# Code bias added by VectorE with the minimum, scaled scores kept in SBUF, and scores of two pixel halves as 64-row tiles

## The diff under test

The score of a tile is now the sum of three products, high by high, high by low and low by high, each contracted over 64 rows; the two pixel halves (rows 0 to 63 and 64 to 127) are two tiles in different PSUM banks, and both are read where they lie, with no placed copies. The bias of the codes isn't a row of the product any more: a matmul spreads it over all partitions once per image, and VectorE adds it, scales, and takes the minimum in one operation, whose 32-bit output goes to SBUF. ScalarE reads that instead of the PSUM bank. The scores wait for VectorE's operation of three rounds before, and GpSimd's split for the scores. Changed semaphore counts and some of the set-up are left out here.

```diff
-        negsharp = sb("negsharp", [P, 3, 2])
+        negsharp = sb("negsharp", [P, 8, 2])
...
@@ -146,11 +146,12 @@
         R1h = R1[:, 0:8192].bitcast(F16)
         XH = [R1h[:, 1024 * u:1024 * (u + 1)] for u in range(2)]
         XL = [R1h[:, 2048 + 1024 * u:3072 + 1024 * u] for u in range(2)]
-        HQ = [[R1h[:, 4096 + 2048 * u + 1024 * q:5120 + 2048 * u + 1024 * q] for q in range(2)] for u in range(2)]
-        LQ = [[R1h[:, 8192 + 2048 * u + 1024 * q:9216 + 2048 * u + 1024 * q] for q in range(2)] for u in range(2)]
 
         OTw = [R1[:, 6144 + 512 * i:6656 + 512 * i] for i in range(4)]
-        sharp = [SCR[:, 2816 + 256 * i:3072 + 256 * i].bitcast(F16) for i in range(16)]
+        sharp = [R1[:, 2048 + 512 * i:2560 + 512 * i] if i < 8 else SCR[:, 2816 + 512 * (i - 8):3328 + 512 * (i - 8)]
+                 for i in range(16)]
+        shift_rows = SCR[:, 6912:7040]
+        code_bias = SCR[:, 7040:7552]
         XN = [SCR[:, 1024 * u:1024 * (u + 1)] for u in range(2)]
 
         OH = [[SCR[:, 2048 + 256 * i + P * t:2048 + 256 * i + P * (t + 1)] for t in range(2)] for i in range(3)]
...
@@ -405,28 +404,6 @@
                 barrier(sp, b, 4)
 
 
-                def place(n, u, first):
-                    if not first:
-                        sp.wait_ge(s_sc, (n - 1) * 16)
-                        past(sp)
-                    sp.wait_ge(s_xh, n + 1)
-                    for q in range(2):
-                        rows = slice(C * q, C * q + C)
-                        sp.dma_start(HQ[u][q][0:C, :], XH[u][rows, :]).then_inc(s_hl[u], 16)
-                        sp.dma_start(LQ[u][q][C:P, :], XH[u][rows, :]).then_inc(s_hl[u], 16)
-                    sp.wait_ge(s_xl, n + 1)
-                    for q in range(2):
-                        rows = slice(C * q, C * q + C)
-                        sp.dma_start(LQ[u][q][0:C, :], XL[u][rows, :]).then_inc(s_hl[u], 16)
-
-                sp.wait_ge(s_pad, 2 * b + 1)
-                past(sp)
-                place(b * 32, 0, True)
-                place(b * 32 + 1, 1, True)
-                with sp.Fori(0, 15) as i:
-                    for u in range(2):
-                        n = b * 32 + 2 * i + u
-                        place(n + 2, u, False)
                 barrier(sp, b, 5)
 
                 halves_of(None if last else b + 1, b)
@@ -729,35 +706,39 @@
 
                 stats(2)
 
-                pe.wait_ge(s_bias, 2 * b + 1)
-                pe.matmul(bank(6)[C:C + 1, :], nbh[:], cq[:], start=True, stop=True).then_inc(s_cb, 1)
+                pe.wait_ge(s_bias, 2 * b + 2)
+                past(pe)
+                pe.matmul(bank(6), shift_rows, cq[:], start=True, stop=True).then_inc(s_cb, 1)
 
                 def scores(k):
 
                     c, h = k // 8, k % 8
-                    px, q, hh = h // 4, h // 2 % 2, h % 2
+                    pix = slice(h * P, (h + 1) * P)
                     if h == 0:
-                        pe.wait_ge(s_hl[c % 2], 96 * (b * 16 + c // 2 + 1))
+                        pe.wait_ge(s_xh, b * 32 + c + 1)
+                        pe.wait_ge(s_xl, b * 32 + c + 1)
+                        past(pe)
+                    if k >= 3:
+                        pe.wait_ge(s_mxs, b * 512 + 2 * (k - 3) + 2)
+                    for i, (left, table) in enumerate(((XH, score_hi), (XH, score_lo), (XL, score_hi))):
+                        for q in range(2):
+                            rows = slice(C * q, C * q + C)
+                            t = pe.matmul(bank(2 * (k % 3) + q), left[c % 2][rows, pix], table[rows, :],
+                                          start=i == 0, stop=i == 2)
+                            if i == 2:
+                                t.then_inc(s_sc, 1)
+
+                def turn_one_hots(k):
+
+                    pe.wait_ge(s_oh, b * 512 + 2 * k + 2)
+                    if k % 2 == 0:
+                        if k:
+                            pe.wait_ge(s_tc, b * 128 + k // 2)
+                        else:
+                            pe.wait_ge(s_cb, 2 * b + 2)
                         past(pe)
                     for t2 in range(2):
-                        pix = slice(px * 512 + (2 * hh + t2) * P, px * 512 + (2 * hh + t2 + 1) * P)
-                        dst = bank(2 * (k % 3) + t2)
-                        if k >= 3:
-                            pe.wait_ge(s_oh, b * 512 + 2 * (k - 3) + t2 + 1)
-                        pe.matmul(dst, LQ[c % 2][q][:, pix], code_low[:], start=True, stop=False)
-                        if k == 0 and t2 == 0:
-                            pe.wait_ge(s_bias, 2 * b + 2)
-                        pe.matmul(dst, HQ[c % 2][q][0:97, pix], code_top[0:97, :], start=False,
-                                  stop=True).then_inc(s_sc, 1)
-
-                def turn_one_hots(k):
-
-                    pe.wait_ge(s_oh, b * 512 + 2 * k + 2)
-                    if k % 2 == 0 and k:
-                        pe.wait_ge(s_tc, b * 128 + k // 2)
-                        past(pe)
-                    for t2 in range(2):
-                        at = (2 * (k % 2) + t2) * P
+                        at = (2 * t2 + k % 2) * P
                         t = pe.transpose(bank(6)[:, at:at + P], OH[k % 3][t2], id32[:])
                     t.then_inc(s_oht, 1)
 
@@ -770,8 +751,9 @@
                         past(pe)
                     for table in (code_hi, code_lo):
                         for q in range(2):
-                            ot = OTw[(2 * j + q) % 4].bitcast(F8).rearrange("p (n e) -> p n e", e=4)
-                            t = pe.matmul(bank(7)[q * C:(q + 1) * C, :], table[:, part, :], ot[:, :, part],
+                            at = 6144 + 1024 * (j % 2)
+                            ot = R1[:, at:at + 1024].bitcast(F8).rearrange("p (g q n e) -> p g q n e", g=2, q=2, e=4)
+                            t = pe.matmul(bank(7)[q * C:(q + 1) * C, :], table[:, part, :], ot[:, :, q, :, part],
                                           start=part == 0 and table is code_hi, stop=part == 3 and table is code_lo)
                     if part == 3:
                         t.then_inc(s_cd, 1)
@@ -1001,8 +983,8 @@
                     if t2 == 0 and k >= 3:
                         act.wait_ge(s_oht, b * 256 + k - 2)
                     past(act)
-                    act.activation(OH[k % 3][t2].bitcast(F8), bank(2 * (k % 3) + t2), ACT.Exp,
-                                   bias=negsharp[:, k % 3, t2:t2 + 1], scale=SHARP, saturate=False).then_inc(s_oh, 1)
+                    act.activation(OH[k % 3][t2].bitcast(F8), sharp[(2 * k + t2) % 16], ACT.Exp,
+                                   bias=negsharp[:, k % 8, t2:t2 + 1], scale=-1.0, saturate=False).then_inc(s_oh, 1)
 
                 def copy_turned(g):
                     act.wait_ge(s_oht, b * 256 + 2 * g + 2)
...
-            dve.tensor_copy(code_top[0:C, :], cq[0:C, :])
-            dve.tensor_copy(code_low[0:C, :], cq[0:C, :]).then_inc(s_prep, 1)
-            dve.tensor_copy(hi16, cq[:]).then_inc(s_prep, 1)
+            dve.tensor_copy(score_hi[:], cq[:]).then_inc(s_prep, 1)
...
-            dve.tensor_tensor(code_low[C:P, :], cq[C:P, :], hi16[C:P, :], ALU.subtract)
+            dve.tensor_tensor(score_lo[:], cq[:], score_hi[:], ALU.subtract).then_inc(s_prep, 1)
...
@@ -1370,27 +1350,26 @@
 
                 stats(2)
 
-                dve.tensor_copy(nbh[0:C, :], nb[0:C, :]).then_inc(s_bias, 1)
+                dve.tensor_copy(shift_rows[0:C, :], wide(nb[0:C, :], P)).then_inc(s_bias, 1)
+                dve.tensor_copy(shift_rows[C:P, :], wide(nbh[C:P, :], P)).then_inc(s_bias, 1)
                 for u in range(2):
                     dve.wait_ge(s_xh, b * 32 + u + 1)
                     dve.scalar_tensor_tensor(XL[u], X[:, u * 1024:(u + 1) * 1024], rs, XH[u],
                                              ALU.mult, ALU.subtract).then_inc(s_xl, 1)
                     if u == 0:
                         dve.wait_ge(s_cb, 2 * b + 1)
-                        dve.tensor_copy(code_top[C:C + 1, :], bank(6)[C:C + 1, :]).then_inc(s_cb, 1)
-                        dve.wait_ge(s_cb, 2 * b + 2)
-                        dve.tensor_tensor(code_top[96:97, :], bank(6)[C:C + 1, :], code_top[C:C + 1, :],
-                                          ALU.subtract).then_inc(s_bias, 1)
+                        dve.tensor_copy(code_bias, bank(6)).then_inc(s_cb, 1)
+                dve.wait_ge(s_cb, 2 * b + 2)
+                past(dve)
 
                 def maximum(k):
+                    if k >= 8:
+                        dve.wait_ge(s_oh, b * 512 + 2 * (k - 8) + 2)
+                    dve.wait_ge(s_sc, b * 512 + 2 * k + 2)
+                    past(dve)
                     for t2 in range(2):
-                        n = 2 * k + t2
-                        dve.wait_ge(s_sc, b * 512 + n + 1)
-                        if n % 8 == 0 and n >= 16:
-                            dve.wait_ge(s_mxs, b * 512 + n - 8)
-                            past(dve)
```

(31 more changed lines are left out.)

## The computation

```python
def _nearest_indices(xf, codebook):
    d = jnp.sum(xf * xf, axis=-1, keepdims=True) - 2.0 * (xf @ codebook.T) + jnp.sum(codebook * codebook, axis=-1)
    return jnp.argmin(d, axis=-1)

def _L2_conv_ref(x, codebook):
    xf = x.reshape(-1, x.shape[-1])
    idx = _nearest_indices(xf, codebook)
    codes = codebook[idx].reshape(x.shape)
    return codes

def _gn(v, G=32, eps=1e-5):
    B_, H_, W_, C_ = v.shape
    g = v.reshape(B_, H_, W_, G, C_ // G)
    m = jnp.mean(g, axis=(1, 2, 4), keepdims=True)
    s = jnp.var(g, axis=(1, 2, 4), keepdims=True)
    return ((g - m) / jnp.sqrt(s + eps)).reshape(v.shape)

...
x = x + _L2_conv_ref(_gn(x), L2_conv_codebook)
```

## The kernel as it stood

| | value |
|---|---|
| median of three runs | 9274.84 us |
| profiled execution: its own time | 9281.76 us |
| profiled execution: its span | 9280.0 us |
| busy TensorE / VectorE / ScalarE / GpSimd | 91% / 78% / 59% / 32% |
| the same in 6400 to 6500 us, within the quantiser of one image | 100% / 97.7% / 88.1% / 42.3% |
| granted TensorE clock, run / that stretch | 0.94 / 1.00 of full |
| chain that ended last, by engine | TensorE 81%, VectorE 6%, ScalarE 4%, DMA 2% |
| scans on VectorE (L1392), 4096 | 2625.8 us, 688 ns each |
| exponentials on ScalarE (L1004), 4096 | 2474.1 us, 694 ns each |
| score matmuls (L747 and L750), 4096 each | 385 and 383 ns each |

### One profiled run, no edit

One profiled execution on the slowest core, in us unless ns is written; L12 is line 12 of the kernel. 1 busy time (PEld: TensorE's weight loads), 2 busy tenths in 40 slices (PEclk: granted clock), 3 DMA queues, 4 the chain that ended last, 5 costly groups with the idle time before them and its releaser, 6 DMA issues.

```text
span 9280.0 us, 200386 instructions
## 1 busy us (share of the span) xinstructions
PE 8423.2 (91%) x57424; PEld 4661.7 (50%) x57424; DVE 7251.2 (78%) x15959; ACT 5499.2 (59%) x9896; POOL 2935.9 (32%) x2756
## 2 busy tenths in 40 slices
PE   3789997899988998899988999899998899988999
PEld 2544455444564445644555445564455544555444
DVE  4779877797678976799767996679976798777984
ACT  2658536585366843678436783368834587355862
POOL 2324223242232422334223332224322243332420
PEclk7889999899989999899998999989999899998999
DMA  6112351123511234122441224312243122521212
GB/s 171 57 49 62 76 132 45 51 62 84 135 36 49 62 94 126 38 46 62 101 112 38 54 58 114 96 38 61 57 121 87 38 61 55 129 80 42 62 46 62
DMA packets 1178260, 683.85 MB, mean 74 GB/s; under 512 B 779520, under 2 KB 1044960, under 8 KB 1167072
## 3 DMA queue, kind: packets, MB, share of 16 engines
q1 hardware_dynamic: 1177312, 672.29, 27.8%
HBM read 295.36 MB, written 175.37 MB: 51 GB/s over the span
## 4 chain that ended last, share of the span: by engine, by line
PE 81%; DVE 6%; issue 5%; ACT 4%; DMA 2%; SPq 1%; DVEq 1%; POOL 1%; ACTq 0%; POOLq 0%
PE PS L478 22%; PE PS L774 11%; PE PS L747 11%; PE PS L750 9%; PE PS L761 5%; PE PS L707 4%; PE PS L583 3%; PE PS L457 3%; PE PS L496 2%; PE PS L466 2%; PE PS L614 2%; PE PS L566 1%; PE PS L714 1%; PE PS L656 1%; ACT PS L926 1%
## 5 line engine op out<-in xcount | busy, mean ns | idle before, releaser
L1392 DVE TENSOR_SCALAR_CACHE_REDUCE SCR<-PS 128x512 f16<-128x512 f32 x4096 | 2625.8, 688 | 46.2 <-PE PS L750 39.9
L1004 ACT ACTIVATE SCR<-PS,negsharp 128x512 fp8e4<-128x512 f32 x4096 | 2474.1, 694 | 0.1
L478 PE MATMUL PS<-R,conv_hi 128*128 128x512 f16 x6336 | 1957.7, 378 | 42.8 <-POOL R L1474 42.0
L747 PE MATMUL PS<-code_low,R 128*128 128x512 f16 x4096 | 1576.2, 385 | 44.6 <-DMA R<-R 38.3
L750 PE MATMUL PS<-code_top,R 97*128 97x512 f16 x4096 | 1569.6, 383 | 0.0
L478 PE MATMUL PS<-R,conv_lo 128*128 128x512 f16 x3168 | 1194.4, 378 | 0.0
L865 ACT ACTIVATE R<-PS 128x256 f32<-128x256 f32 x512 | 196.1, 383 | 1600.0 <-PE PS L496 1487.5
L1070 DVE BATCH_NORM_STATS2 bnst<-X 128x6 f32<-128x512 f32 x1536 | 1001.3, 685 | 50.9 <-ACT X L833 42.9
L478 PEld LDWEIGHTS PS<-R,conv_hi 128*128 128x128 f16 x6336 | 605.6, 96 | 756.2 <-issue 58.0
L1534 POOL TENSOR_TENSOR R<-X,tiny 128x1024 f16<-128x1024 f32 x240 | 454.3, 1893 | 1633.3 <-DMA R<-R 1633.3
L1012 ACT ACTIVATE R<-PS 128x512 int32<-128x512 int32 x1024 | 611.5, 597 | 403.6 <-PE PS L761 402.9
(11 more groups left out here) (180 smaller groups left out, 14473.0 us busy)
## 6 DMA issues: line engine op xcount, KB each, us to landing
R<-R SPq DMA_DIRECT2D x1536, 128.0 KB, 2.3
SCR<-x SPq DMA_DIRECT2D x512, 256.0 KB, 3.1
out<-R SPq DMA_DIRECT2D x248, 512.0 KB, 3.2
R<-mode_halves SPq DMA_DIRECT2D x48, 1024.0 KB, 4.8
SCR<-x SPq DMA_DIRECT2D x512, 64.0 KB, 2.7
row_bands<-SCR SPq DMA_DIRECT2D x120, 256.0 KB, 2.4
R<-row_bands SPq DMA_DIRECT2D x48, 512.0 KB, 7.1
SCR<-x SPq DMA_DIRECT2D x512, 32.0 KB, 2.5
```

What stands on the lines that cost most here:

```text
L478: t = pe.matmul(dst, w3[:, pr * 3 + tap, :], src[u][:, kk0 + pr:kk0 + pr + count, jj, p0:p0 + P], start=i == 0, stop=i == len(taps) - 1)
L747: pe.matmul(dst, LQ[c % 2][q][:, pix], code_low[:], start=True, stop=False)
L1004: act.activation(OH[k % 3][t2].bitcast(F8), bank(2 * (k % 3) + t2), ACT.Exp, bias=negsharp[:, k % 3, t2:t2 + 1], scale=SHARP, saturate=Fal ...
L1392: dve.tensor_scalar(sharp[n % 16], bank(2 * (k % 3) + t2), -SHARP, FAR, ALU.mult, ALU.min, accum_out=negsharp[:, k % 3, t2:t2 + 1]).then_i ...
```

## On the chip

Change in run time: -2.4%.

The changed kernel takes 9059.15 us, median of four runs (9055.81 to 9060.9), against 9277.14 us before (four runs): 218 us less, a ratio of 0.9763 with a 95% interval of 0.9746 to 0.978. The forecast was 9150, with a range from 9060 to 9450.

The account below looks back on a forecast made before the run. The prediction took VectorE to bound the quantiser after the change, with TensorE no longer limiting. About 100 us from 512 periods and 25 us from the stage's start gave 9275 - 125 = 9150 us, range 9060 to 9450.

Parts of the forecast that it names:

- TensorE and VectorE are both nearly full in the quantiser: Quantiser, about 430 us of each of eight images: VectorE needs 6.28 us of the 6.61 us period, mostly waiting for TensorE otherwise.
- The statistics step keeps VectorE for 0.70 us and the add of codes for 0.69: VectorE in the quantiser: these two make 1.39 us a period, beside eight scans of 0.61 us.
- Four of sixteen score slots fall away, 6.61 becomes at most 5.73 us, and TensorE stops limiting: TensorE in the quantiser: twelve pairs of 64-row matmuls replace sixteen full-height ones a period, saving four slots of 0.22 us.
- VectorE then sets the end, at 6.4 us a period: Quantiser: VectorE limits after the change, with 0.2 us saved in each of 512 periods, about 100 us.
- the term of 0.1 for extra waits: VectorE in the quantiser: some 0.1 us added to each period for the extra waits.
- The fused operation may lack the overlap with the accumulator read, and then 9445 us: VectorE's new scan at 0.70 us each: period 6.99 us, 195 us more less 25; chance of slower by over 0.2%: 0.31.
- ScalarE's source no longer holds back the scores: Quantiser: ScalarE, 88% busy, reads SBUF instead of PSUM, so its source stops delaying scores; no size given.
- The start of the stage gives 3 us an image: Quantiser's start: first scores no longer wait 4.66 us for placed halves; 3 us per image, 25 us in all.
- The range: Whole kernel: forecast span from 9060 to 9450 us around the likeliest 9150.

Follow-up runs that it names:

- the first run: Changed kernel, but a round's scores wait until ScalarE has made the one-hots of three rounds before, instead of for VectorE's operation: 9430.75 us, ratio 1.0169.

## Afterwards

### Why the prediction was wrong, though its direction was right

The main cause of the gain is TensorE's work in the quantiser. There it set the pace before the change and it still does after it: two rounds took 3.31 us on TensorE and now take 3.11. That is 0.38 us for each of 512 periods of four rounds, about 197 us, and the start of the stage gave 3.3 us an image, 26 in all. Together they are the 224 us that the stage lost; the program lost 218 (9277.14 to 9059.15 us), so some 6 us were given back outside it. The forecast of 9150 us had a gain of 125. That the gain is TensorE's is shown by the changed kernel with as many full-height score matmuls as before and all the rest of the change: it took 9233 us, only 40 less than the kernel before, most of that at the start of the stage.

*TensorE and VectorE are both nearly full in the quantiser.* Right as the shares go, but the limit wasn't shared. VectorE had 0.53 us of room in a period of 6.61, not 0.33. With three full-height score matmuls a round, which takes TensorE out of the way, ten VectorE operations took 6.08 us.

*The statistics step keeps VectorE for 0.70 us and the add of codes for 0.69.* This failed. I took for the price of the first its distance to the next row, and for the second its recorded length. Once TensorE is out of the way both let the next one start after 0.61 us. The 0.70 was a wait for TensorE that ran while the operation before was still being recorded, so the profile showed no idle time. In the kernel before, the last score matmul of that tile is this row:

```profile
6464.42 0.38 PE L750 MATMUL PS<-code_top,R 97*128 97x512 f16 x1
```

It ended at 6464.80 us, and the scan began at 6464.84. Behind the add, where the matmul had ended 0.20 us before the scan, what the old 0.69 was made of isn't shown; that it isn't the add's price is, by the later 0.61.

*Four of sixteen score slots fall away, 6.61 becomes at most 5.73 us, and TensorE stops limiting.* This is the step that failed most. The pairs do run in one slot of 0.22 us each. But scores on 64 rows stand next to transposes on 128, and each time the shape changes TensorE pauses: 0.09 us before the transposes and 0.16 behind them, 0.50 us a period out of the 0.88 saved. So TensorE's period is 6.23, not 5.73. With the low by low product added as a fourth pair on 64 rows, two rounds took 3.55 us and the kernel 9482 us; with four full-height matmuls in their place, equal in slots (though not in the scores that they make), 3.29 us and 9233 us. This agrees with the Trainium skill, TensorEngine Tiling (Array Packing), section Key Properties: "Mode switching requires drain: Changing tiling mode (not just tile) drains the TensorE". The trace has a pause at both changes of shape, 0.09 and 0.16 us; that it is a drain is the page's word, and the rows show only that the weights for the transposes, and for the scores behind them, are no longer loaded ahead. The sum of the prediction had no term for it, although it spoke of the new shape.

*VectorE then sets the end, at 6.4 us a period.* Wrong in kind and in size. The measured 6.23 is TensorE's number: the fourth product added 0.44 us to two rounds, all that its two slots take. VectorE's own need was 6.08 us, 0.32 less than the 6.4 of the sum: 0.20 of it by the prices of the statistics step and of the add, the rest the term of 0.1 for extra waits and rounding. That term was no cost at all: one more semaphore count a round left the kernel at 9063 us. The period was forecast 0.17 us too long, 87 us in 512, and this is the miss between 9150 and 9059. It is as small as that by luck, since two errors pulled apart. With VectorE's true 6.08 and TensorE still put at 5.73, the same sum would have given 9275 - 512 x 0.53 - 25 = 8979 us, 80 us too fast.

*The fused operation may lack the overlap with the accumulator read, and then 9445 us.* It didn't happen. Its read is an instruction of its own, as the old scan's was, and the next operation starts after 0.61 us.

*ScalarE's source no longer holds back the scores.* This was said in half a sentence and given no weight, and it deserves more. With the release given back to ScalarE the changed kernel took 9431 us, more than before the change, with TensorE waiting 0.24 to 0.29 us for ScalarE once in two rounds. (That run waited for both tiles of a round, where the kernel before waited for each by itself, so its loss isn't that of the old order of waits.) By itself it is worth nothing: put into the old kernel alone, it left the quantiser at 442.7 us an image and the whole at 9301 us. So the shorter scores need a release earlier than that of the first run, but the release isn't the cause of the gain.

*The start of the stage gives 3 us an image.* Right: 3.3. The first scores wait no longer for copies placed by DMA. The first scan came 12.9 us after the aggregation of the statistics and comes 9.6 after it now; in the kernel before with the early release alone, where the copies stay, it came at 13.0.

*The range.* Its lower end, 9060, lies 21 us under what a period at VectorE's floor as I had read it, 6.28 us, would give: 9275 - 512 x 0.33 - 25 = 9081. The floor was really 6.08, so the kernel could do better than my best case, and with 6.23 it did.

### What to carry to other kernels

When two engines are both over 97% busy, the profile's idle times don't tell which one limits. Add a known piece of work to the one and see whether the whole of it is paid: here 0.44 us of 0.44 for two slots on TensorE. A distance between two instructions is the price of the first only where the second wasn't waiting, so compare the start with the end of what feeds it before you take it into a floor. And when you count what narrower TensorE tiles save, count the changes of shape in the stream as well: here two changes in two rounds took 0.25 us of the 0.44 that the pairs saved, and grouping work of one shape together is the next thing to try (not tried here).

### What the runs showed of the hardware

Two matmuls of 512 columns on rows 0 to 63 and 64 to 127, into different banks, took one slot of 0.22 us at the full granted clock, like one matmul on all rows. Going from 64-row scores to full-height 32-bit transposes cost 0.09 us and coming back 0.16 us, and the weights of the transposes were no longer loaded during the last score; between full-height or 97-row scores and the transposes there was no gap. The fused add, scale and minimum from a PSUM and an SBUF source was recorded with 0.69 us for 512 columns and let the next operation start after 0.61 us, just as the scan with one source did; where nothing held VectorE back, the statistics step and the add of codes did so too, with 0.75 us recorded. ScalarE's exponential took 711 ns from SBUF in 32 bits and 694 ns from PSUM.
